# Constant multiplications on TensorE between the stages of the feed-forward, attention and gated layers

### What does this kernel compute?

```python
x = x + _L0_xattn_ref(_layernorm(x), ctx, ctx, ...)
x = x + _L0_attn_ref(_layernorm(x), ...)     # dynamic convolution
x = x + _L0_ffn_ref(_layernorm(x), ...)      # bit_linear, conv1d, silu, bit_linear
x = x + _L1_xattn_ref(_layernorm(x), ctx, ctx, ...)   # causal
x = x + _L1_attn_ref(_layernorm(x), ...)
x = x + _L1_ffn_ref(_layernorm(x), ...)      # (silu(gate) * up) @ down
```

### Which lines change?

A helper multiplies the constant tile `ones` by the constant `ident`, both 128x128 in f32, a given number of times, into part of a PSUM bank that nothing reads at that time. It is called at the points below, in the order of TensorE's program; each call stands behind the wait above it.

```diff
+def stay_busy(pe, keep, out, count):
+    for _ in range(count):
+        pe.matmul(out, keep["ones"][:], keep["ident"][:], start=True, stop=True)
 # ternary_ffn
         def _(pe):
+            spare, unread = ps_b[:, 3, 0:P], ps_a[:, 0, 0:P]
             after(pe, done)
+            stay_busy(nc.tensor, keep, spare, 20)
+            pe.wait_ge(normed_n, NORM_ALL)
+            stay_busy(nc.tensor, keep, spare, 8)
+            pe.wait_ge(q_steps, KT)
+            stay_busy(nc.tensor, keep, spare, 3)
             for t in range(KT):
                 pe.wait_ge(xq_n, (3, 5, 7, 8)[t])
...
+            stay_busy(nc.tensor, keep, spare, 6)
             pe.wait_ge(w1.cut_n, w1.PIECES)
             pe.wait_ge(xt_lo, KT)
...
                 ins.then_inc(h_full, 1)
+            stay_busy(nc.tensor, keep, unread, 16)
+            pe.wait_ge(most_n, HT // PAIR - 1)
+            stay_busy(nc.tensor, keep, unread, 2)
             pe.wait_ge(most_n, HT // PAIR)
...
             ins.then_inc(most_full, 1)
+            stay_busy(nc.tensor, keep, unread, 4)
             pe.wait_ge(wide_n, KT)
...
             ins.then_inc(col_full, 1)
+            stay_busy(nc.tensor, keep, unread, 6)
             pe.wait_ge(w2.cut_n, w2.PIECES)
...
                         ins.then_inc(out_full, 1)
+            stay_busy(nc.tensor, keep, unread, 10)
 # attention_layer (both attention layers of the second block)
+                spare = bank[:, KT - TURNED, 0:P]
                 after(pe, done)
+                stay_busy(nc.tensor, keep, spare, 8)
+                pe.wait_ge(normed_n, KT)
+                stay_busy(nc.tensor, keep, spare, 4)
...
                 turn()
+                stay_busy(nc.tensor, keep, spare, 6)
 # gated_ffn
+                spare = ps_g[:, 1, 0:P]
                 after(pe, done)
+                stay_busy(nc.tensor, keep, spare, 8)
+                pe.wait_ge(normed_n, KT)
+                stay_busy(nc.tensor, keep, spare, 4)
...
                     ins.then_inc(turned, 1)
+                stay_busy(nc.tensor, keep, spare, 6)
                 pe.wait_ge(xt_lo, KT)
```

### What does the profiler show before the change?

How to read it: one execution, slowest core, us unless ns; L and a number is a source line. 1 busy time by engine, 2 the same in 40 slices (tenths; PEclk the granted TensorE clock), 3 DMA queues, 4 the chain that set the end, 5 groups by cost and what they waited for, 6 DMA issues and landing times. The chain is left out here.

```text
span 1637.9 us, 24039 instructions
## 1 busy us (share of the span) xinstructions
PE 1536.0 (94%) x8272; PEld 896.8 (55%) x8272; DVE 1305.4 (80%) x3141; ACT 1157.9 (71%) x2188; POOL 259.6 (16%) x274
## 2 busy tenths in 40 slices
PE   7999999999999999999999999998967779889898
PEld 6666666666666644444444444444645455644776
DVE  4777777777777689999999999998878786597442
ACT  4666666666666599999999999994857356577431
POOL 6223322432243500000000000002000220410000
PEclk9999999999999999999999999999988769979899
DMA  7533334343433695655555555625200361542320
GB/s 213 173 130 128 141 117 136 122 148 111 143 115 132 195 204 123 179 122 129 125 127 128 129 129 128 146 65 190 103 18 10 90 157 48 133 114 66 96 92 26
DMA packets 111622, 199.84 MB, mean 122 GB/s; under 512 B 11881, under 2 KB 18057, under 8 KB 110990
## 3 DMA queue, kind: packets, MB, share of 16 engines
q1 hardware_dynamic: 111502, 198.32, 42.9%
HBM read 130.80 MB, written 54.71 MB: 113 GB/s over the span
## 5 line engine op out<-in xcount | busy, mean ns | idle before, releaser
L638 ACT ACTIVATE mix_probs<-l0x_bank 128x512 f32<-128x512 f32 x1024 | 508.6, 626 | 24.5 <-PE l0x_bank L709 24.5
L414 DVE CUSTOM_DVE_ANT_0 cm_above<-l0x_bank,cm_above 128x256 f32<-128x256 f32 x1024 | 372.8, 421 | 115.0 <-ACT cm_above L348 115.0
L670 DVE TENSOR_TENSOR mix_psums<-mix_psums,mix_probs 128x2048 f32<-128x2048 f32 x192 | 440.1, 2292 | 20.5 <-ACT mix_probs L638 0.9
L348 ACT ACTIVATE cm_above<-l0x_bank 128x512 f32<-128x512 f32 x512 | 279.4, 600 | 113.6 <-PE l0x_bank L459 113.5
L709 PE MATMUL l0x_bank<-l0x_qs,mix_ks 98*128 98x512 f32 x1024 | 280.0, 414 | 0.0
L709 PEld LDWEIGHTS l0x_bank<-l0x_qs,mix_ks 98*128 98x128 f32 x1024 | 182.3, 188 | 163.9 <-ACT mix_probs L638 82.6
L734 PE MATMUL l0x_bank<-mix_probs,mix_v 128*32 128x512 f32 x2048 | 245.3, 597 | 0.0
L41 PE MATMUL l0x_bank<-cm_wv,cm_ctx 128*128 128x512 f32 x816 | 223.9, 411 | 0.0
L41 PE MATMUL l0x_bank<-cm_ctx,cm_wk 128*128 128x512 f32 x816 | 223.7, 410 | 0.0
L41 PEld LDWEIGHTS l0x_bank<-cm_ctx,cm_wk 128*128 128x128 f32 x816 | 143.1, 188 | 56.4 <-issue 31.3
L41 PEld LDWEIGHTS l0x_bank<-cm_wv,cm_ctx 128*128 128x128 f32 x816 | 143.3, 188 | 55.9 <-issue 31.2
(11 more groups left out here) (370 smaller groups left out, 1728.5 us busy)
## 6 DMA issues: line engine op xcount, KB each, us to landing
mix_ks<-ctx_keys SPq DMA_DIRECT2D x192, 256.0 KB, 4.4
ctx_keys<-cm_k_cut SPq DMA_DIRECT2D x34, 1024.0 KB, 4.4
cm_ctx_raw<-ctxT SPq DMA_DIRECT2D x34, 512.0 KB, 6.7
ctx_values<-cm_v SPq DMA_DIRECT2D x17, 1024.0 KB, 5.2
mix_v<-ctx_values SPq DMA_DIRECT2D x64, 256.0 KB, 2.7
w_raw<-L_ffn_w SPq DMA_DIRECT2D x8, 1024.0 KB, 9.5
at_ks<-ctx_keys SPq DMA_DIRECT2D x12, 256.0 KB, 9.9
gu_raw<-L_ffn_w_gate SPq DMA_DIRECT2D x3, 1024.0 KB, 5.1
```

Source lines behind the costliest of these rows:

```text
L348: nc.scalar.activation(above[n % MX_SLOTS][:], bank[:, b:b + 2, HALF:], ACT.Relu).then_inc(max_cut, 1)
L414: nc.vector.tensor_tensor_reduce(out=rest, in0=bank[:, b + j, 0:HALF], in1=rest, scale=1.0, scalar=-FAR, op0=ALU.add, op1=ALU.max, accum_o ...
L638: nc.scalar.activation(probs[n % NPROBS][:, j, t, :], bank[:, i % RING, :], ACT.Exp, scale=SCALE).then_inc(ring_read, 1)
L670: nc.vector.tensor_tensor(total[:], total[:], p[:, :, t, :], ALU.add).then_inc(tile_added, 1)
```

### What were the times without the change?

| what | value |
|---|---|
| median of 3 runs | 1640.17 us (1635.78 to 1644.97) |
| profiled execution | 1640.03 us |
| its span | 1637.9 us |
| mean granted TensorE clock | 0.96 |
| TensorE busy (PE) | 1536.0 us, 94% |
| VectorE busy (DVE) | 1305.4 us, 80% |
| ScalarE busy (ACT) | 1157.9 us, 71% |

### Faster or slower?

New time over old: 0.9955, so close to no change.

| | before | after |
|---|---|---|
| median | 1641.86 us, 20 runs (1635.78 to 1649.07) | 1635.20 us, 20 runs (1632.97 to 1636.72) |
| ratio | | 0.9955, 95% interval 0.9945 to 0.9965 |
| profiled execution, its span | 1640.03, 1637.9 us | 1635.68, 1633.9 us |
| mean granted clock | 0.960 | 0.974 |
| TensorE busy | 1536.0 us | 1559.2 us |

The kernel is faster by 0.45%. The profiled execution of before happens to lie 1.8 us under its median, and that of after 0.5 us over its own, so the two traces differ by 4.0 us in span and not by 6.7.

What follows compares the result with a forecast made beforehand. TensorE was taken to be on the path at the hand-overs, at clock 0.50 after idling. Gains 3 x 1.6 + 3.7 + 2.4 = 10.9 us, less delays, net about 9.8 us: 1630 us, range 1624 to 1639.

Steps and rivals of the forecast that it cites:

- likeliest class forecast: Whole kernel: the class faster was given chance 0.60, against same 0.36 and slower 0.04.
- Transposes, 1.6 us in each of the gated and the two attention layers: Sixteen transposes behind the layer norm: at full clock some 2 us, a gain of 1.6 us in each later layer.
- First product of the gated layer, 2.0 us: Gated layer's first 48 products: 13.18 us against 11.20 us for the next 48, 2.0 us more, counted as gain.
- Causal attention, 3.3 us for transposes and product: Causal attention: 1.6 us from its transposes and 1.7 us from its first 48 products, 12.87 us against 11.20.
- Nothing lost further on: Behind the improved stages: the sum held no later loss, only the added multiplications' delays as price.
- Feed-forward layer, 2.4 us less its delays, about 1.9 us: Feed-forward layer: 0.9 us before the first product and 1.5 us of the second product's slow first third.
- Price of 0.2 us behind each set of transposes and 0.3 us at the barrier: Six multiplications take 1.6 us in a 1.4 us wait: 0.2 us late, four times; 0.3 us at feed-forward's barrier.
- The way to the other side: Multiplications leave gaps, clock still falls, each six takes 3.1 us in a 1.4 us wait: 1648 us.

### Why was the prediction right in its cause and too large in its size?

The time fell because TensorE's clock stayed at its full level, 2.4 GHz, through hand-overs between stages in which it had fallen to 1.2 GHz, and the transposes and products behind them ran faster. With the same multiplications cut to one row and one column, the clock was 0.50 at the gated layer's transposes again, they took 3.68 us in place of 2.03, and the kernel took 1.0012 of the time before (0.9999 to 1.0026) in place of 0.9955. The Trainium skill, "TensorE: Matmul & The Clock Gate", section "Part 1: The HAM clock gate", says that "the default state is throttled, and activity releases the throttle". The full multiplications agree: the clock was 1.00 at the gated layer's transposes. The small ones left it at 0.50 in a stretch in which the profile shows TensorE busy for 2.60 of 2.60 us.

The forecast was 9.8 us less, 1630 us in a range of 1624 to 1639. The medians differ by 6.7 us: 1635.2 us, inside the range. The two traces differ by only 4.0 us in span, and that is what the layers' rows can account for: 1.4 us in the feed-forward layer, 2.0 us in the gated layer and some 0.6 us in the self-attention (an estimate from single executions). So the sum was too large by more than the medians show. The likeliest class forecast was faster by over 0.5%; the ratio, 0.9955 with 0.9945 to 0.9965, puts most of its weight within 0.5%.

- **Transposes, 1.6 us in each of the gated and the two attention layers: right on TensorE, too large as a saving.** They took 2.03 us after 3.66 us in the gated layer and 2.02 us after 3.63 us in the self-attention. In the gated layer the product then began 1.3 us earlier. In the self-attention it began 1.8 us earlier, and 0.6 us of that was left behind the product: VectorE's query subtractions, behind a wait for GpSimd's cutting of the weights, began 29.2 us behind the layer's first statistics before and 29.5 us after.
- **First product of the gated layer, 2.0 us: right in kind, 1.7 us in size** (13.18 to 11.46 us).
- **Causal attention, 3.3 us for transposes and product: this step failed.** The product fell from 12.87 to 11.50 us, but the stretch from the first layer-norm statistics to the first row maximum of the scores stayed at 24.0 us. I had followed TensorE alone. VectorE has one order, and in it the subtractions that give the queries' low parts stand behind a wait for the values' transfer, which grew from 2.41 to 4.58 us, and two mask casts. With the subtractions moved ahead in both kernels, the multiplications saved 2.6 us in this stretch (27.94 to 25.35 us).
- **Nothing lost further on: this step failed.** The gated layer's last product starts behind a wait that got no multiplications. It took 33.41 us after 32.46 us, because the clock now fell 1.4 us ahead of it and not as it began, so that it ran low for 5.4 us after 3.4; the wait itself was 3.75 us in both traces. In the kernel with the gated layer's calls alone it took 33.26 us; in the kernels without full multiplications in this layer, 32.28 to 32.48 us. About half of what the layer's first product won was given back.
- **Feed-forward layer, 2.4 us less its delays, about 1.9 us: near.** Its stretch fell by 1.4 us, from 82.8 to 81.4 us, and with its calls alone the ratio was 0.9985 (0.9971 to 0.9999).
- **Price of 0.2 us behind each set of transposes and 0.3 us at the barrier: none was paid.** Six multiplications took 1.50 us and left 0.4 to 0.6 us of wait before the product in all four layers. At the barrier behind the feed-forward layer VectorE waited 2.0 us in both traces.
- **The way to the other side did not come, but it exists.** With one-row, one-column multiplications, six took 2.72 us at the low level, and the gated layer's product began 2.6 us behind the transposes in place of 1.4. With full ones in the attention layers alone, the causal attention began at the low level and its transposes were 1.2 us late.

The runs of before spread over 13.3 us, those of after over 3.8 us. Over 28 runs of the kernel before, time and mean granted clock have a correlation of -0.85, from 1637.49 us at 0.961 to 1649.62 us at 0.953; after the change the clock of every run was 0.972 to 0.975. So part of the gain may be that runs with longer low stretches no longer occur; a correlation does not show it, and a forecast from one trace, of 1640.03 us, could not see it.

The self-attention's stretch fell by 3.0 us, more than its transposes can give. VectorE's wait for the transfer of the last sums was 3.60 us in the trace of before and 1.71 us after; it was also short, 1.44 and 1.98 us, in the kernels with the calls of the gated or the feed-forward layer alone. So 1.9 of the 3.0 us are not the work of that layer's multiplications. The causal attention's stretch grew by 1.9 us; 1.6 us of it is a longer wait for another such transfer, 2.82 us after 1.20 us. What stays open is why these transfers land later in one trace than in another, and where the kernel with the attention layers' calls alone saves its 0.19%: its trace shows 121.2 us of self-attention against 121.4, and no gain in the causal attention.

### What carries over to other kernels?

Follow a faster stage through every engine's own order up to the next common point before booking its gain: here a 1.4 us faster product ended in a longer VectorE wait. Filler on an idle TensorE pays where the work behind it is TensorE's and on the path, and where the filler fits the wait and the trace shows that the clock holds: here it held with full multiplications and fell with small ones. Look at the clock of the first wait without filler too: it fell earlier in that wait, and 0.95 us went back.

### What did the runs show of the hardware?

Two 128x128 casts of VectorE took 3.6 us, overlapped with each other, while GpSimd's memset of 6.95 us ran, and ended with it, at 1312.7 us; moved behind the memset, they took 0.22 us each. The memset, from the trace of after:

```profile
1305.72 6.95 POOL L1708 MEMSET at_ks<- 32x8192 f32 x1
```

The Trainium skill, "SBUF — State Buffer", section "Who interferes with whom", says that a VectorE copy or cast in a two-port mode and a GpSimd instruction exclude each other for the whole instruction. The trace agrees: 3.57 against 0.22 us.

Small multiplications, with a median of 245 ns for an instruction in the gated layer against 275 ns for full ones, made TensorE's busy row look alike and left the clock at 0.50 at the transposes. In these traces the busy row did not tell at which level the clock was.
